# The head of qkv: two rotation deltas behind the first slots, unread matmuls between the turns, a chunk's turns one slot on

## The chip, the cores and the metric

One core of one Trainium2 chip runs the whole program. The metric is the device time in microseconds of one execution, of which the median over several is taken. TensorE does the matmuls, VectorE, ScalarE and GpSimd the rest, SyncE issues most of the DMAs; each engine runs its own instructions in order, and they wait for each other by semaphores.

## The reference

Two stages over `x` of shape (2, 1024, 288). The first rotates every token within a subspace of 64 dimensions; the second is a transformer block with 16 heads of 18 whose normalised input is scaled and shifted by the condition.

```python
U, _ = jnp.linalg.qr(P)                        # 288 x 64
R = expm(skew(silu(cond) @ W.T + b))           # 64 x 64 for each of 2 batches
z = x @ U
x = x + (z @ R - z) @ U.T                      # the rotation delta
shift, scale, gate, ... = split(silu(c) @ ada_w + ada_b, 6)
h = layernorm(x) * (1 + scale) + shift
q, k, v = h @ qkv_w + qkv_b                    # (..., 3, 16, 18)
x = x + gate * (softmax(q k^T / sqrt(18)) v @ proj_w + proj_b)
x = x + gate2 * mlp(layernorm(x) * (1 + scale2) + shift2)     # gelu, 1152 wide
```

## The kernel before

The 2048 tokens are 16 tiles of 128 (`t`), four to a chunk (`TPC` = 4, chunks n = 0 to 3). The program runs in stages: the QR, the matrix exponential and the loading of weights up to about 110 us; then qkv for all chunks (to about 196 us), attention, the projection and the MLP. The change is at the head of qkv.

Each tile first gets its rotation delta: `delta(t)`, three matmuls on TensorE (L762), and `rotated(t)` on VectorE, which adds it to X (L1428). For the first chunk ScalarE copies the sum instead. `stat(l, t)` takes mean and variance of a tile on VectorE (bn_stats L1350, bn_aggr L1352). For a chunk, `norm_var` makes one small VectorE instruction of the four variances, `norm_root` takes the root on ScalarE, `norm_scales` are five small VectorE instructions, and `source` writes the four normalised tiles (L1387). `stat` of a tile needs that tile rotated, and the variance of a chunk needs all four.

A chunk is then turned (transposed) on TensorE in three blocks of its 288 dimensions, `turn(n, (b,))` (L789), ScalarE reads each turned block twice, in fp32 and as an fp16 high half, with scale and shift (`turn_out`, L1121), and VectorE subtracts the two for the low half (`split`, L1412). The three blocks of chunks 1 to 3 use one PSUM bank (`TRB[0]`), so a turn waits for the cast of the one before (`cast_done`). Chunk 0 is done in two halves of two tiles each, "h", with banks of their own: TensorE's turns are L884, ScalarE's passes L1169 and VectorE's `split_pair(b, h)` L1451. Tiles 0 and 2 are the first half, 1 and 3 the second.

qkv runs in 48 slots `gu`, twelve to a chunk, in the order q, k, v for tiles 0, 2, 1, 3 of the chunk. One slot is seven matmuls (L862) into one of three banks. For q and k ScalarE then writes the high half (`high`, L1140) and VectorE the low half (`low`, L1473); for v ScalarE copies the values (L1132). A slot of q or k needs the low half made three slots before (`qk_low`), a slot of v the value copy (`v_copied`), since that frees the bank. Slots 0 to 5 need only the first half of chunk 0; slot 6 needs all of it (`split_done` 3), and slot 12 all of chunk 1. From slot 5 on, four in six slots also carry a `turn_heads(pr, j)` on TensorE (eight transposes, L814), followed by `heads_out`, a copy on ScalarE for even j (L1153) and on VectorE for odd j (L1416).

The order of each engine's work is written out by hand in loops over `gu`. `TURN_AT[n]` gives the slots m of chunk n in which the blocks of chunk n + 1 are turned, cast and split, ahead of the slot's own qkv; TensorE, ScalarE and VectorE all read it. `DELTA_AT[n]` gives the slots of the deltas of chunk n + 2. A slot on TensorE is: turn, qkv, turn_heads, delta. On VectorE it is: split, low half, other work of the slot, heads_out, rotated. At slot 0 the other work is the rest of chunk 1's statistics and `norm_var(1)`, at slot 1 `norm_scales(1)`, at slots 2 and 3 `source(1, ...)`, two tiles each. On ScalarE `norm_root(1)` stands behind the high half of slot 1.

Ahead of slot 0 TensorE runs the turns of both halves of chunk 0, then deltas 6 and 7, then seven (`WARM`) matmuls of 512 columns into bank 6 that nobody reads (L890). Delta t waits until VectorE has added delta t - 2, whose bank it uses.

Of the kernel before, what the change touches and what calls it, by code (L numbers as in the profile page):

```python
# [16 lines left out]
P = 128  # L17
NT = B * T // P
CH = 512
NCH = B * T // CH  # L20
TPC = CH // P
# [10 lines left out]
def build(nc, x, c, pmat, wskew, bskew, qkv_w, qkv_b, proj_w, proj_b, fc1_w, fc1_b, fc2_w, fc2_b, ada_w, ada_b, out):  # L32
    with ExitStack() as ctx:
# [7 lines left out]
        bank = [psum[:, i, :] for i in range(8)]  # L41
# [26 lines left out]
        WQ = sb("WQ", [P, 5, 3 * D], F16)  # L68
# [119 lines left out]
        fill_ready, fill_done = sem("fill_ready"), sem("fill_done")  # L188
# [4 lines left out]
        delta_ready, x_rot = sem("delta_ready"), sem("x_rot")  # L193
# [77 lines left out]


        TURN1_AT = {2 * NCH: (3, 5, 7), 2 * NCH + 1: (5, 7, 8), 2 * NCH + 2: (3, 5, 7)}
        TURN_AT = ((5, 6, 7), (2, 4, 6), (2, 4, 6), ())
        DELTA_AT = ((4, 5, 6, 7), (1, 3, 5, 7))
        FC2_AT = (2, 4, 6, 8)

# [32 lines left out]
        GATE_BANK = [bank[1], bank[6], bank[5], bank[6]]  # L310
        EXP_TABLE_AT = 2 * NQ + 1
        NSLOT = NQ * NCH + 3
        WARM = 7

        def unit(gu):

# [3 lines left out]
        def turn_at(gu):  # L320

            pr, j = divmod(gu - 5, 6)
            return (pr, j) if 0 <= pr < 2 * NCH and j < 4 else None
# [246 lines left out]
        def _(pe):  # L570
            def clock(out, left, cols):

                pe.matmul(out[:, 0:cols], left, left[:, 0:1].broadcast_to([P, cols]), start=True, stop=True)
# [176 lines left out]
            def delta(t, parts=slice(0, 3)):  # L750

                if t == TPC:
                    pe.wait_ge(bn_s, 2 * TPC)
                if t >= TPC:
                    pe.wait_ge(x_rot, max(t - 1, TPC))
                b, a = divmod(t, 8)
                g = slice(R * b, R * b + R)
                out = XB[t] if t < TPC else FILL[t % 2]
                for z, r in ((0, 0), (1, 0), (0, 1))[parts]:
                    if t == 0 and r:  # L760
                        pe.wait_ge(rot_sb, 4)
                    mm = pe.matmul(out[:, 0:D], ZS[g, z, P * a:P * a + P], ROT[g, r, :], start=t >= TPC and z + r == 0, stop=r == 1)  # L762
                    if r:
                        mm.then_inc(delta_ready, 1)
# [76 lines left out]
            def qkv(gu):  # L841
                n, i, a, w = unit(gu)
                if gu == 6:
                    pe.wait_ge(split_done, 3)
                if gu % NQ == 0:
                    if n:
                        pe.wait_ge(split_done, 3 * n + 2)
                    else:
                        pe.wait_ge(ahead_split, 2)
                        pe.wait_ge(weights, 2)  # L850
                        pe.wait_ge(ht_ones, 2)
                if gu >= 3 and w == 2:
                    pe.wait_ge(v_copied, gu // 3)
                elif gu >= 3:
                    pe.wait_ge(qk_low, lows(gu - 3))
                for p_, (a_, w_, r) in enumerate(PARTS):
                    if gu % NQ == 0 and p_ == 6:
                        if n:
                            pe.wait_ge(split_done, 3 * n + 3)
                        else:  # L860
                            pe.wait_ge(ahead_split, 3)
                    mm = pe.matmul(UB[gu % 3][:, 0:D], HT[0:r, n % 2, a_, P * a:P * a + P], WQ[0:r, w_, D * w:D * w + D],  # L862
                                   start=(p_ == 0), stop=(p_ == 6))
                mm.then_inc(qk_ready, 1)
# [6 lines left out]
            for t in range(TPC, TPC + 2):  # L871
                delta(t)
                clock(PIV[1], ident[:, :], 2 * P)
            for h in range(2):
                for b in range(3):
                    r0, rows = BLK[b][0], 96 if b == 2 else P
                    if h:
                        pe.wait_ge(ahead_high, b + 1)
                    for i, j in enumerate((h, h + 2)):
                        if b == 0:  # L880
                            pe.wait_ge(xn_main, 2 * h + i + 1)
                        if b == 2:
                            pe.wait_ge(xn_ready if h else ahead_xn, 1)
                        mm = pe.transpose(TR0[b][0:rows, P * j:P * j + P], XN[:, 0, j, r0:r0 + rows], ident[:, :])  # L884
                    mm.then_inc(tr_ready if h else ahead_turned, 1)
            for t in range(TPC + 2, 2 * TPC):
                delta(t)
            pe.wait_ge(fill_done, NFILL)
            for _ in range(WARM):
                pe.matmul(bank[6], WQ[:, 0, 0:P], WQ[:, 0, 0:CH], start=True, stop=True)  # L890
            for gu in range(NSLOT):
                n, m = divmod(gu, NQ)
                if n < NCH:
                    if m in TURN_AT[n]:
                        turn(n + 1, (TURN_AT[n].index(m),))
                    qkv(gu)
                if turn_at(gu):
                    turn_heads(*turn_at(gu))
                if gu in ROWS_EARLY:
                    max_turn(ROWS_EARLY[gu])  # L900
                if gu in AHEAD:
                    maxima(AHEAD[gu])
                if n + 2 < NCH and m in DELTA_AT[n]:
                    delta(TPC * (n + 2) + DELTA_AT[n].index(m))
# [334 lines left out]
        def _(dve):  # L1239
# [105 lines left out]
            def stat(l, t):  # L1345

                idx = NT * l + t
                if t >= 2 or l:
                    dve.wait_ge(bn_s, 2 * idx - 2)
                dve.bn_stats(BN[:, t % 2, :], XB[t][:, 0:D] if t < TPC and l == 0 else X[:, t, :]).then_inc(bn_s, 1)  # L1350
                dve.wait_ge(bn_s, 2 * idx + 1)
                dve.bn_aggr(MV[:, l, t, :], BN[:, t % 2, :]).then_inc(bn_s, 1)  # L1352
# [72 lines left out]
            def rotated(t, measured=True):  # L1425

                dve.wait_ge(delta_ready, t + 1)
                dve.tensor_tensor(X[:, t, :], FILL[t % 2][:, 0:D], X[:, t, :], ALU.add).then_inc(x_rot, 1)  # L1428
                if not measured:
                    return  # L1430
                dve.wait_ge(x_rot, t)
                if t % TPC:
                    stat(0, t - 1)
                if t % TPC == TPC - 1:
                    dve.wait_ge(x_rot, t + 1)
                    stat(0, t)
# [10 lines left out]
            def split_pair(b, h):  # L1447
                dve.wait_ge(ahead_high if h == 0 else cast_done, b + 1)
                dve.wait_ge(ahead_full if h == 0 else t32_ready, b + 1)
                rows = slice(32, 64) if b == 2 else slice(0, P)  # L1450
                dve.tensor_tensor(pair(HT[rows, 0, 4 if b == 2 else 2 + b, :], h), pair(T32[rows, b % 2, :], h),  # L1451
                                  pair(HT[rows, 0, 4 if b == 2 else b, :], h), ALU.subtract).then_inc(ahead_split if h == 0 else split_done, 1)
# [3 lines left out]
            split_pair(1, 0)  # L1456
            split_pair(2, 0)
            split_pair(0, 1)
            rotated(TPC + 2, False)
            split_pair(1, 1)  # L1460
            split_pair(2, 1)
            rotated(TPC + 3, False)
            dve.wait_ge(x_rot, TPC + 3)
            stat(0, TPC + 1)
            def low(gu):
                n, i, a, w = unit(gu)
                if w == 2:
# [9 lines left out]
            for gu in range(NSLOT):  # L1477
                n, m = divmod(gu, NQ)
                if n < NCH:
                    if m in TURN_AT[n]:  # L1480
                        split(n + 1, (TURN_AT[n].index(m),))
                    low(gu)
                if gu == 0:
                    dve.wait_ge(x_rot, 2 * TPC)
                    stat(0, TPC + 2)
                    stat(0, TPC + 3)
                    norm_var(1)
                if gu == 1:
                    norm_scales(1)
                if gu in (2, 3):  # L1490
                    source(1, 0, (range(0, 2), range(2, 4))[gu - 2])
                if turn_at(gu) and turn_at(gu)[1] % 2:
                    heads_out(*turn_at(gu))
                if gu in AHEAD:
                    maximum(AHEAD[gu])
                if n + 2 < NCH and m in DELTA_AT[n]:
                    rotated(TPC * (n + 2) + DELTA_AT[n].index(m))
                if n + 2 < NCH:
                    if m == 2 * TPC:
                        norm_var(n + 2)  # L1500
                    if m == 2 * TPC + 2:
                        norm_scales(n + 2)
                    if m in (2 * TPC + 2, 2 * TPC + 3):
                        source(n + 2, 0, (range(0, 2), range(2, 4))[m % 2])
# [124 lines left out]
```

## Time and profile before

| | |
|---|---|
| median of 3 runs | 381.06 us (379.57 to 381.27) |
| the profiled execution | 380.86 us, of which the span is 379.0 us |
| TensorE busy | 365.1 us, 96% |
| VectorE, ScalarE, GpSimd busy | 264.8, 198.0, 169.9 us |
| instructions | 10097 |
| granted clock of TensorE, mean | 1.00 |

The span goes from the first to the last instruction in the trace; the time of the execution holds what lies around it too. All rows come from this one execution. Engines in the rows: PE is TensorE, PEld its weight load (which overlaps the matmuls), DVE is VectorE, ACT ScalarE, POOL GpSimd, SP SyncE. Two instructions of one engine can overlap in the timeline, as the second starts while the first drains; what counts for the pace is the distance from start to start.

### The profile page before, as it was taken

To read this page: it belongs to the slowest core of one execution; us is meant where nothing else is said; L and a number is where in the kernel's file an instruction comes from. 1 tells how busy PE (TensorE), PEld (TensorE's weight loads), DVE (VectorE), ACT (ScalarE), POOL (GpSimd) and SP (SyncE) were. 2 spreads that over 40 slices of the span, in tenths; PEclk is the share of its full clock that TensorE was granted. 3 is DMA by queue.
4 is the path that set the end of the run, shared out by engine and by line. 5 is a ranking of instruction groups with operands and counts; after the bars stand their busy time and mean duration, and the time that the engine had idled before them with its cause. 6 is when DMAs were issued, how large, how long until landed. Compare 5 with 4: busy or idle time off the path is not lost.

```text
span 379.0 us, 10097 instructions
## 1 busy us (share of the span) xinstructions
PE 365.1 (96%) x3995; PEld 241.3 (64%) x3995; DVE 264.8 (70%) x774; ACT 198.0 (52%) x400; POOL 169.9 (45%) x216
## 2 busy tenths in 40 slices
PE   8999999999997999999999999998999999999996
PEld 3565545566654677778876666786555666665674
DVE  1488897567767888897774445878997775663642
ACT  3236643453327688797678777667753522511100
POOL 5009999998510116766399991156000101100220
PEclk9999999999999999999999999999999999999999
DMA  5999400010000013334142031000000000000011
GB/s 156 278 342 292 137 3 4 1 19 3 2 1 2 16 33 64 69 61 72 46 75 30 2 50 22 2 0 2 0 2 16 17 31 18 16 33 16 18 47 48
DMA packets 11250, 19.35 MB, mean 51 GB/s; under 512 B 4347, under 2 KB 8031, under 8 KB 11076
## 3 DMA queue, kind: packets, MB, share of 16 engines
q1 hardware_dynamic: 7874, 13.96, 12.3%
q0 software_dynamic: 3328, 4.73, 6.7%
q8 instruction: 32, 0.52, 0.6%
q14 instruction: 16, 0.13, 0.1%
HBM read 13.88 MB, written 4.73 MB: 49 GB/s over the span
## 4 chain that ended last, share of the span: by engine, by line
PE 78%; DVE 11%; ACT 6%; issue 3%; ACTq 0%; DVEq 0%
PE psum L1009 14%; PE psum L1025 14%; PE psum L862 10%; PE psum L579 5%; PE psum L936 4%; PE psum L814 3%; PE psum L789 3%; ACT big L1192 2%; PE psum L987 2%; PE psum L679 2%; DVE scratch L1305 2%; PE psum L950 2%; PE psum L919 2%; PE psum L635 2%; DVE big L1264 2%
## 5 line engine op out<-in xcount | busy, mean ns | idle before, releaser
L1009 PE MATMUL psum<-scratch,W 128*128 128x512 f16 (+1 forms) x252 | 57.9, 379 | 0.0
L1025 PE MATMUL psum<-W,big 128*128 128x288 f16 x432 | 55.1, 286 | 0.0
L1233 ACT ACTIVATE big<-psum 128x512 f32<-128x512 f32 x36 | 21.3, 597 | 57.3 <-PE psum L1009 52.3
L567 POOL TENSOR_TENSOR X<-X,scratch 128x288 f32<-128x288 f32 x16 | 13.5, 855 | 83.6 <-DVE big L1580 83.6
L1025 PEld LDWEIGHTS psum<-W,big 128*128 128x128 f16 x432 | 42.2, 98 | 12.9
L862 PE MATMUL psum<-WQ,scratch 128*128 128x288 f16 (+1 forms) x336 | 47.6, 286 | 0.4 <-DVE stage L1473 0.4
L1009 PEld LDWEIGHTS psum<-scratch,W 128*128 128x128 f16 (+1 forms) x252 | 24.7, 98 | 25.6
L862 PEld LDWEIGHTS psum<-WQ,scratch 128*128 128x128 f16 (+1 forms) x336 | 31.3, 98 | 8.4 <-DVE stage L1473 0.7
L1192 ACT ACTIVATE big<-psum 128x1024 f32<-128x1024 f32 x32 | 31.3, 1024 | 7.9 <-PE psum L919 7.8
L1578 DVE TENSOR_SCALAR big<-big 128x512 f16<-128x512 f32 x36 | 15.6, 434 | 26.9 <-ACT big L1233 26.8
L1079 ACT ACTIVATE scratch<-psum,scratch 64x65 f32<-64x65 f32 x63 | 19.5, 309 | 26.6 <-DVE scratch L1305 26.6
L579 PE MATMUL psum<-ident 128*128 128x512 f16 x89 | 32.3, 411 | 0.0
L1121 ACT ACTIVATE scratch<-psum,MOD 128x512 f32<-128x512 f32 (+3 forms) x42 | 30.2, 773 | 3.0 <-PE psum L789 2.7
L429 POOL DMA_DIRECT2D value_rows<-scratch x16 | 10.0, 627 | 46.7 <-ACT scratch L1132 46.7
L439 POOL DMA_DIRECT2D big<-value_rows x48 | 30.3, 646 | 0.4 <-POOL scratch L557 0.3
L1140 ACT ACTIVATE stage<-psum 128x576 f16<-128x576 f32 x32 | 20.8, 650 | 12.5 <-PE psum L862 12.2
L1580 DVE SCALAR_TENSOR_TENSOR big<-big 128x512 f16<-128x512 f32 x36 | 26.3, 732 | 1.2
L1076 ACT ACTIVATE scratch<-scratch 64x1 f32<-64x1 f32 x63 | 12.8, 203 | 26.9 <-DVE scratch L1300 26.2
L562 POOL TENSOR_TENSOR X<-X,big 128x288 f32<-128x288 f32 x16 | 13.0, 825 | 23.6 <-ACT big L1204 23.2
L1531 DVE COPY WQ<-psum 128x512 f32<-128x512 f32 x15 | 9.7, 686 | 18.8 <-PE psum L936 18.8
L1300 DVE RECIPROCAL scratch<-psum 128x1 f32<-128x1 f32 (+1 forms) x65 | 10.9, 167 | 16.9 <-PE psum L691 14.6
L683 PE MATMUL psum<-scratch,ident 64*64 64x65 f32 x128 | 21.6, 251 | 0.9 <-DVE scratch L1305 0.3
(223 smaller groups left out, 784.1 us busy)
## 6 DMA issues: line engine op xcount, KB each, us to landing
X<-in_x_dram SPq DMA_DIRECT2D x4, 576.0 KB, 14.9
value_rows<-scratch POOLq DMA_DIRECT2D x16, 144.0 KB, 3.0
out_dram<-big SPq DMA_DIRECT2D x16, 144.0 KB, 1.7
big<-in_L_cond_W_dram SPq DMA_DIRECT2D x1, 2268.0 KB
big<-in_L_cond_ada_w_dram SPq DMA_DIRECT2D x2, 864.0 KB, 18.1
big<-value_rows POOLq DMA_DIRECT2D x48, 36.0 KB, 2.4
stage<-in_L_cond_fc_w_dram SPq DMA_DIRECT2D x1, 1296.0 KB, 19.1
big<-in_L_cond_fc_w_dram SPq DMA_DIRECT2D x1, 1152.0 KB
```

Of the source, the lines that this page charges most:

```text
L439: pool.dma_start(VGS[w % 6].rearrange("p (g d) -> p g d", d=32)[at:R * (m // 4) + R:4, :, 0:DH], src).then_inc(v_in[w], 16)
L579: pe.matmul(out, ones16[:, 0:P], ones16[:, 1:2].broadcast_to([P, CH]), start=True, stop=True)
L683: pe.matmul(PIV[k % 2][UPPER, 0:R + 1], ident[UPPER, k:k + 1].broadcast_to([R, R]), GA[UPPER, k:R + k + 1], start=True, stop=True).then_in ...
L862: mm = pe.matmul(UB[gu % 3][:, 0:D], HT[0:r, n % 2, a_, P * a:P * a + P], WQ[0:r, w_, D * w:D * w + D], start=(p_ == 0), stop=(p_ == 6))
L1009: mm = pe.matmul(FB[idx % 3], W1[0:r, w_, P * m:P * m + P], HT[0:r, n % 2, a_, :], start=(p_ == 0), stop=(p_ == 6))
L1025: mm = pe.matmul(YB[t % 2][:, 0:D], g[:, a_, f, cols], W2[:, w_, f, :], start=(f == 0 and a_ + w_ == 0), stop=(f == NF - 1 and w_ == 1))
L1079: act.activation(ROWS[LOWER, k % 4, :], PIV[k % 2][UPPER, 0:R + 1], ACT.Copy, scale=RHO[:, k:k + 1]).then_inc(row_ready, 1)
L1121: act.activation(dst, src, ACT.Identity, scale=MOD[0:rows, 2 * l + 1, b, batch:batch + 1], bias=MOD[0:rows, 2 * l, b, batch:batch + 1]).th ...
L1140: act.mul(dst[:, :, 0:2, :] if w else dst[:, :, 0:3:2, :], src.unsqueeze(2).broadcast_to([P, H, 2, DH]), QSCALE / (FINE * FINE)).then_inc( ...
L1192: act.activation(E[:, s_ % 2, :, :], (psum[:, 0:2, :], psum[:, 3:5, :], psum[:, 5:7, :])[score_pair(s_)], ACT.Exp, scale=DH ** -0.5 / (QSC ...
L1233: act.activation(G32[:, idx % 2, :], FB[idx % 3], ACT.Gelu, scale=1.0 / (FINE * FINE)).then_inc(gelu_sb, 1)
L1580: dve.scalar_tensor_tensor(out=GT[c_ % 2][:, 1, m, :], in0=G32[:, idx % 2, :], scalar=FINE, in1=GT[c_ % 2][:, 0, m, :], op0=ALU.mult, op1= ...
```

## The change

Five edits, all at the head of qkv:

1. Deltas 6 and 7 on TensorE move from ahead of slot 0 to behind the qkv of slot 0 and of slot 1.
2. The seven unread matmuls ahead of slot 0 go. Three of the same kind stand between the turns of the two halves of chunk 0, and two each behind the first and the second turn of the second half; the wait for `fill_done` moves with the first three.
3. On VectorE `split_pair(1, 1)` goes ahead of `rotated(6)`.
4. `stat` of tile 5 moves from ahead of the low half of slot 0 to behind it, in front of the statistics of tiles 6 and 7.
5. The turns, casts and splits of chunk 1 go from slots 5, 6, 7 to slots 6, 7, 8.

```diff
--- before.py
+++ after.py
@@ -271,7 +271,7 @@
 
 
         TURN1_AT = {2 * NCH: (3, 5, 7), 2 * NCH + 1: (5, 7, 8), 2 * NCH + 2: (3, 5, 7)}
-        TURN_AT = ((5, 6, 7), (2, 4, 6), (2, 4, 6), ())
+        TURN_AT = ((6, 7, 8), (2, 4, 6), (2, 4, 6), ())
         DELTA_AT = ((4, 5, 6, 7), (1, 3, 5, 7))
         FC2_AT = (2, 4, 6, 8)
 
@@ -310,7 +310,6 @@
         GATE_BANK = [bank[1], bank[6], bank[5], bank[6]]
         EXP_TABLE_AT = 2 * NQ + 1
         NSLOT = NQ * NCH + 3
-        WARM = 7
 
         def unit(gu):
 
@@ -871,6 +870,11 @@
             for t in range(TPC, TPC + 2):
                 delta(t)
                 clock(PIV[1], ident[:, :], 2 * P)
+            def warm(n):
+
+                for _ in range(n):
+                    pe.matmul(bank[6], WQ[:, 0, 0:P], WQ[:, 0, 0:CH], start=True, stop=True)
+
             for h in range(2):
                 for b in range(3):
                     r0, rows = BLK[b][0], 96 if b == 2 else P
@@ -883,17 +887,19 @@
                             pe.wait_ge(xn_ready if h else ahead_xn, 1)
                         mm = pe.transpose(TR0[b][0:rows, P * j:P * j + P], XN[:, 0, j, r0:r0 + rows], ident[:, :])
                     mm.then_inc(tr_ready if h else ahead_turned, 1)
-            for t in range(TPC + 2, 2 * TPC):
-                delta(t)
-            pe.wait_ge(fill_done, NFILL)
-            for _ in range(WARM):
-                pe.matmul(bank[6], WQ[:, 0, 0:P], WQ[:, 0, 0:CH], start=True, stop=True)
+                    if h and b < 2:
+                        warm(2)
+                if h == 0:
+                    pe.wait_ge(fill_done, NFILL)
+                    warm(3)
             for gu in range(NSLOT):
                 n, m = divmod(gu, NQ)
                 if n < NCH:
                     if m in TURN_AT[n]:
                         turn(n + 1, (TURN_AT[n].index(m),))
                     qkv(gu)
+                if gu < 2:
+                    delta(TPC + 2 + gu)
                 if turn_at(gu):
                     turn_heads(*turn_at(gu))
                 if gu in ROWS_EARLY:
@@ -1456,12 +1462,10 @@
             split_pair(1, 0)
             split_pair(2, 0)
             split_pair(0, 1)
+            split_pair(1, 1)
             rotated(TPC + 2, False)
-            split_pair(1, 1)
             split_pair(2, 1)
             rotated(TPC + 3, False)
-            dve.wait_ge(x_rot, TPC + 3)
-            stat(0, TPC + 1)
             def low(gu):
                 n, i, a, w = unit(gu)
                 if w == 2:
@@ -1482,6 +1486,7 @@
                     low(gu)
                 if gu == 0:
                     dve.wait_ge(x_rot, 2 * TPC)
+                    stat(0, TPC + 1)
                     stat(0, TPC + 2)
                     stat(0, TPC + 3)
                     norm_var(1)
```

## Rows read from the trace of the kernel before

**Rows 1.** The page: busy times, granted clock in 40 slices, the chain by engine.

```profile
PE 365.1 (96%) x3995; PEld 241.3 (64%) x3995; DVE 264.8 (70%) x774; ACT 198.0 (52%) x400; POOL 169.9 (45%) x216
...
PEclk9999999999999999999999999999999999999999
...
PE 78%; DVE 11%; ACT 6%; issue 3%; ACTq 0%; DVEq 0%
```

**Rows 2.** The chain of waits, 105 to 150 us: start, length, what.

```profile
120.50 0.84 PE psum L762 x6
121.34 1.62 PE psum L890 x7
...
129.89 0.86 PE psum L862 x7
130.75 0.45 PE psum L814 x8
131.19 0.47 PE psum L762 x3
131.67 0.58 PE psum L789 x4
...
137.82 2.58 PE psum L862 x21
```

**Rows 3.** Timeline of TensorE: start, busy, engine, line, what, [idle before <-releaser].

```profile
118.28 0.44 PE L884 MATMUL psum<-ident,scratch 128*128 128x128 f32 x2 [0.68 <-ACT scratch L1169]
...
126.76 1.03 PE L862 MATMUL psum<-WQ,scratch 128*128 128x288 f16 x7 [0.35 <-DVE stage L1473]
...
128.20 0.65 PE L789 MATMUL psum<-ident,scratch 128*128 128x128 f32 x2
...
129.22 0.67 PE L789 MATMUL psum<-ident,scratch 128*128 128x128 f32 x2 [0.37 <-DVE scratch L1387]
...
131.60 0.66 PE L789 MATMUL psum<-ident,scratch 128*128 128x128 f32 x4
```

**Rows 4.** Timeline of ScalarE over the same stretch.

```profile
117.20 5.55 ACT L1169 ACTIVATE scratch<-psum,MOD 128x256 f32<-128x256 f32 x12 [2.16 <-PE psum L884]
...
123.86 0.65 ACT L1140 ACTIVATE stage<-psum 128x576 f16<-128x576 f32 x1 [1.11 <-PE psum L862]
...
126.49 0.39 ACT L1132 ACTIVATE scratch<-psum 128x288 f32<-128x288 f32 x1
...
129.93 1.45 ACT L1121 ACTIVATE scratch<-psum,MOD 128x512 f32<-128x512 f32 x2 [1.44 <-PE psum L789]
...
131.56 1.02 ACT L1153 COPY big<-psum 128x1024 f16<-128x1024 f16 x1
```

**Rows 5.** Timeline of VectorE over the same stretch.

```profile
122.78 0.42 DVE L1451 TENSOR_TENSOR scratch<-scratch 32x256 f16<-32x256 f32 x1 [0.48 <-ACT scratch L1169]
...
123.23 0.46 DVE L1428 TENSOR_TENSOR X<-psum,X 128x288 f32<-128x288 f32 x1
123.60 0.45 DVE L1350 BATCH_NORM_STATS2 BN<-X 128x6 f32<-128x288 f32 x1
...
124.54 0.46 DVE L1473 SCALAR_TENSOR_TENSOR stage<-psum,stage 128x288 f16<-128x288 f32 x1 [0.27 <-ACT stage L1140]
...
124.92 0.45 DVE L1350 BATCH_NORM_STATS2 BN<-X 128x6 f32<-128x288 f32 x1
...
125.50 0.43 DVE L1350 BATCH_NORM_STATS2 BN<-X 128x6 f32<-128x288 f32 x1
...
126.25 0.45 DVE L1473 SCALAR_TENSOR_TENSOR stage<-psum,stage 128x288 f16<-128x288 f32 x1
...
128.39 0.44 DVE L1473 SCALAR_TENSOR_TENSOR stage<-psum,stage 128x288 f16<-128x288 f32 x1
...
128.75 0.75 DVE L1387 TENSOR_SCALAR scratch<-X,MV,ST 128x288 f32<-128x288 f32 x2
```

## The prediction

> **What bounds the kernel now.** I read the page first [rows 1]. TensorE is busy for 96% of the span and the chain that ended last lies on it for 78%, and the granted clock is at its full level in every slice. So time is won here by taking idle or useless time out of TensorE's stream, provided that nothing else ends later. Next I read the chain of waits through the head of qkv [rows 2], then the timeline of the three engines over the same stretch [rows 3 to 5].
>
> The reader should see three losses on TensorE there.
>
> - **The unread matmuls.** Seven matmuls that nobody reads stand on the chain for 1.62 us, just ahead of slot 0's qkv [rows 2].
> - **The wait of slot 4.** Its qkv needs slot 1's low half, and starts 0.35 us late at 126.76 [rows 3]. That low half (126.25, 0.45 us long) stands on VectorE behind the whole chain low half of slot 0, stat of tile 6, stat of tile 7, variance [rows 5].
> - **The turn of slot 5.** TensorE reaches it at 128.20, and VectorE ends the last normalised tile only at 128.75 + 0.75 = 129.50 [rows 3, 5]. Without a wait a turn moves the chain on by 0.58. The turn of slot 6 starts at 131.67 on the chain and the next qkv follows at 132.25. On the timeline that turn stands at 131.60, 0.07 earlier [rows 3]; with the same 0.07 the first turn is at 128.27 on the chain, and the qkv would follow at 128.85. It follows at 129.89 [rows 2]: 1.04 us lost.
>
> From 129.89 on TensorE is full. The work from there to 137.82 is four qkv of 0.86, four turn_heads of 0.45, three deltas of 0.47 and two turns of 0.58, in sum 7.81 us, against 7.93 us measured [rows 2]. What is gained ahead of that point is therefore kept only if ScalarE and VectorE hand on as early.
>
> **The change, part by part.**
>
> *Unread matmuls.* There are seven before and seven after: three between the halves, two behind each of the second half's first two turns. One costs 1.62/7 = 0.23 us [rows 2]. The first turn of the second half waited 0.68 us for ScalarE's cast [rows 3], and three of them take 0.69. The two later turns start in step with the casts, some 0.9 us apart, since ScalarE runs 12 passes in 5.55 us [rows 4]; a turn takes 0.34 to 0.44 of that, so 0.46 hides. Cost: nothing to 0.1 us. Were the cover gone, it would be paid in slots 0 to 3, which have over a microsecond to spare, as shown next.
>
> *The two deltas.* Deltas 6 and 7 took 0.84 us ahead of slot 0 [rows 2] and now take 2 x 0.47 behind slots 0 and 1. The qkv of slot 0 can then start when the last turn of the second half ends, at 120.50 [rows 2]: VectorE's first-half splits run in step with ScalarE's first six passes, which are over near 120.0 [rows 4]. I take qkv 0 at 120.50 on the chain instead of 122.96, which is 2.46 us earlier. Then delta 6 at 121.4, qkv 1 at 121.8, delta 7 at 122.7 (ended 123.25), qkv 2 at 123.2. This lead does not last, because VectorE sets what follows.
>
> *VectorE's order.* split_pair(1, 1) now stands ahead of rotated(6), whose delta ends near 121.9; both fit ahead of the last split at 122.78, which hangs on ScalarE's last pass (117.20 + 5.55 = 122.75) and does not move [rows 4, 5]. Then, with the start-to-start pitches of the same instructions:
>
> - rotated(7) at 123.28 (before 123.23 [rows 5]), since its delta ends at 123.25.
> - The low half of slot 0 follows 0.37 later, as stat of tile 5 did (123.60), at 123.65. Its high half is ready: ScalarE is free at 122.75 and the pass takes 0.65, to 123.42 [rows 4]. Before it was 124.54 [rows 5].
> - stat of tile 5 at 124.03, 0.38 behind. It has moved from ahead of the low half to behind it, and costs 0.58, the pitch from tile 6 to tile 7 (124.92 to 125.50) [rows 5].
> - stat of tile 6 at 124.61, and the low half of slot 1 1.33 later (126.25 - 124.92 [rows 5]), at 125.94.
>
> So slot 1's low half comes at 125.94 for 126.25: 0.31 us. Slot 4's qkv moves by just that, from 126.76 to 126.45. Of the 2.46 us of lead, 2.15 go into a new stall: slot 3 waits for slot 0's low half (to 124.1), ends near 125.1, and TensorE stands idle for about 1.3 us.
>
> *The turns one slot on.* Slot 4 and delta 8 took 128.20 - 126.76 = 1.44 us [rows 3] and now end at 126.45 + 1.44 = 127.9, where the turn stood. Slot 5's qkv now runs first (to 128.8; its bank is free, as slot 2's value copy of 0.39 at 126.49 moves to 126.2 [rows 4]), then turn_heads and delta 9, to 129.7. turn_heads needs slot 3's low half: 128.39 + 0.44 less 0.31 is 128.52, with 0.2 us to spare. The turn needs the last normalised tile: 129.50 less 0.31 is 129.19, with 0.5 us to spare [rows 5]. The 1.04 us of the first turn thus goes away. Were the cover gone, each tenth that VectorE is late past this would come back as a tenth.
>
> *The casts of chunk 1.* All three turns use one bank, so each turn waits until ScalarE has read the one before twice. Such a pair takes 1.45 us, a copy of turned heads 1.02 [rows 4]. The turn ends at 130.3. ScalarE's head copy starts when turn_heads ends at 129.3 and takes until 130.3, so the casts run to about 131.8. TensorE meanwhile does qkv, turn_heads and delta, 0.86 + 0.45 + 0.47 = 1.78, and is at the next turn at 132.0. That leaves 0.2 us to spare in each of the two such places, or up to 0.5 us lost if ScalarE slips by a few tenths in both. Chunk 1's last split comes near 137.8; its reader is slot 12, near 139.4, so that is no bound.
>
> **Sum.** 0.31 + 1.04, and the 0.12 that was missing between 7.81 and 7.93, of which I count 0.1: 1.45 us. The lower bound is 0.31 + 1.04 less 0.5 for the casts, less 0.1 for unread matmuls that don't hide, so about 0.75. The upper bound is 1.45 and what further small waits go in slots 6 to 11, which by the same pitches is at most 0.4, so about 1.85. Behind slot 12 nothing in the diff differs. TensorE is the chain there and the others wait for it, so I carry the gain to the end at its full size. The profiled execution took 380.86 us (span 379.0), so 379.4. The median of the three runs shown is 381.06, 0.2 higher, which gives 379.6. I say 379.5. No change and a change of 0.5% (1.9 us) are about what a measurement of this kernel can tell apart, so the likeliest outcome is a gain below that line.
>
> **A rule weighed.** The trace shows full clock over the whole head, 12 fp32 transposes and their idle times included [rows 1]. The Trainium skill, TensorE: Matmul & The Clock Gate, Part 4 (PE-mode transpose), says that transposes don't count as activity towards the full clock. By that rule the unread matmuls between the turns would protect the clock, and by the row there is nothing to protect: neither adds to the sum.
>
> **The rivals.**
>
> 1. *ScalarE takes part of it back.* Casts and head copies collide in slots 6 to 8 and TensorE waits at the second and third turn. For it: 0.2 us of room. Against it: before, the casts of the first turn ended at 129.93 + 1.45 = 131.38 and TensorE came at 131.60 [rows 3, 4], with as little room. It gives 0.5 to 0.9 us of gain, 380.2.
> 2. *More goes than I count.* The new stall at slot 4 is shorter, since rotated(7) and the stats run closer than the pitches say, or waits of 0.1 us in slots 6 to 11 vanish too. It gives 2.0 to 2.4 us, 378.7. Against it: every link up to slot 1's low half is VectorE's own back-to-back work.
> 3. *The change does nothing.* The first turn's wait only moves: if normalised tiles of chunk 1 came 1 us later than I have them, or if turn_heads 0 held slot 5 up, the 1.04 would stay. It gives 0.3 us, 380.7. Against it: 0.5 and 0.2 us of room.
> 4. *Slower: the clock falls in the new stall.* Between slot 3 and slot 4 TensorE is idle for 1.3 us, longer than any wait among [rows 3], and the granted clock could drop to its lower level. Work then takes twice its time. It decides against the change once more than 1.45 us of work runs at half clock; if the 5 us behind the stall did, the time would be 379.5 + 5 = 384.5. Against it: shorter waits (0.68 in [rows 3]) left the clock full, and the head is now otherwise fuller.
>
> **How the numbers follow.** Forecast 0.6, rival 1 0.13, rival 2 0.13, rival 3 0.08, rival 4 0.06. Rivals 1 and 3 are within 0.5%. Of the forecast, with what two medians scatter (the three runs lie between 379.57 and 381.27), a tenth or so reads as faster than 0.5%; with rival 2 that makes 0.2 faster. Rival 4, and a little of rival 3's scatter, makes 0.07 slower. The rest, 0.73, is the same. The range goes from 378.4 (rival 2 with its upper end) to 381.0 (rival 3 with some scatter) and leaves out the clock.
>
> **What would show it.** In the changed profile the first qkv starts near 120.5 and no unread matmul stands ahead of it; slot 4's qkv starts near 126.45 behind an idle time of about 1.3 us that ends with VectorE's low half; the first turn of chunk 1 runs near 129.7 without a wait; and slot 9 starts near 136.4 for 137.8. Wrong would be: a wait on ScalarE's casts at the turns of slots 7 and 8, a granted clock under 1.00 behind the stall, or a gain at slot 12 that is gone at the first scores.

## The result, and the profile after

The changed kernel takes 377.35 us (median of 6 executions), the kernel before 381.01; the ratio is 0.9915, 95% interval 0.9891 to 0.9939. By the ratio that is 3.2 us less, where 1.5 was forecast, and the time lies under the stated range. The profiled execution took 377.93 us with a span of 376.1. Executions that ran disturbed, several per cent longer at a lower clock, are left out of all ratios and counts below (one of the six here), and so are the profiles of x3 and x5, which fell on such ones.

The page of the changed kernel, in the lines of [rows 1]:

```profile
PE 362.2 (96%) x3995; PEld 239.4 (64%) x3995; DVE 264.8 (70%) x774; ACT 197.8 (53%) x400; POOL 169.6 (45%) x216
...
PEclk9999999999999999999999999999999999999999
...
PE 76%; DVE 13%; ACT 6%; issue 4%; DVEq 0%; ACTq 0%
```

A digit 9 stands for 90% or more. The mean clock of this execution is 0.995, and for some three microseconds, from 45 to 49 us, it is down at about 0.50, well ahead of the head of qkv, without a mark in that row. Time from and to, then busy times by engine, and behind them the granted clock:

```profile
46.00:48.00 2.00, 2.00 (x13) 0.84 (x11) 0.92 (x5) 0.71 (x2) 2.00 (x1) 0.50 0.03 8
```

Timeline of TensorE at the head of qkv after the change (columns as in [rows 3]); L888 are chunk 0's turns, L876 the unread matmuls, L861 qkv, L788 chunk 1's turns, L813 turn_heads:

```profile
114.83 0.82 PE L888 MATMUL psum<-ident,scratch 128*128 128x128 f32 x6
...
116.33 0.44 PE L888 MATMUL psum<-ident,scratch 128*128 128x128 f32 x2
116.60 0.59 PE L876 MATMUL psum<-WQ 128*128 128x512 f16 x2
117.24 0.44 PE L888 MATMUL psum<-ident,scratch 128*128 128x128 f32 x2
...
118.39 1.02 PE L861 MATMUL psum<-WQ,scratch 128*128 128x288 f16 x7
```

```profile
124.50 1.03 PE L861 MATMUL psum<-WQ,scratch 128*128 128x288 f16 x7 [1.24 <-DVE stage L1477]
...
127.82 0.66 PE L788 MATMUL psum<-ident,scratch 128*128 128x128 f32 x4
...
130.19 0.66 PE L788 MATMUL psum<-ident,scratch 128*128 128x128 f32 x4
...
134.34 2.75 PE L861 MATMUL psum<-WQ,scratch 128*128 128x288 f16 x21
...
137.16 0.62 PE L813 MATMUL psum<-order,stage 128*128 128x128 f16 x8
```

Times are compared from the first turn of chunk 0, which stands at 114.83 here and at 116.78 before. Seen from there, the first qkv starts 2.46 us sooner (118.39; 122.80 in the timeline before). Slot 4's qkv starts 0.31 us sooner than in [rows 3], behind a wait of 1.24 us. Chunk 1's first turn at 127.82 has no wait, where [rows 3] has one in the middle of it. VectorE, in the lines of [rows 5], shows rotated(7), the low half of slot 0, stat of tile 5 behind it, and the low half of slot 1 that ends the wait:

```profile
121.35 0.46 DVE L1434 TENSOR_TENSOR X<-psum,X 128x288 f32<-128x288 f32 x1
121.73 0.45 DVE L1477 SCALAR_TENSOR_TENSOR stage<-psum,stage 128x288 f16<-128x288 f32 x1
122.09 0.45 DVE L1356 BATCH_NORM_STATS2 BN<-X 128x6 f32<-128x288 f32 x1
...
123.99 0.45 DVE L1477 SCALAR_TENSOR_TENSOR stage<-psum,stage 128x288 f16<-128x288 f32 x1
```

The first turn, slot 0, slot 9 and slot 11 of the kernel before, to set against 114.83, 118.39, 134.34 and 137.16:

```profile
116.78 0.82 PE L884 MATMUL psum<-ident,scratch 128*128 128x128 f32 x6
...
122.80 3.61 PE L862 MATMUL psum<-WQ,scratch 128*128 128x288 f16 x28
...
137.66 2.75 PE L862 MATMUL psum<-WQ,scratch 128*128 128x288 f16 x21
...
140.36 0.62 PE L814 MATMUL psum<-order,stage 128*128 128x128 f16 x8
```

Slot 9: 137.66 - 116.78 = 20.88 us before, 134.34 - 114.83 = 19.51 after, 1.37 less. At slot 11 it is 1.25 less, since TensorE waits 0.12 us longer for the low half. That is all the head gives in these two profiles, and it is near the 1.45 of the sum. But the span is 2.9 us shorter. The first turn itself comes 1.95 us sooner, in code that the change doesn't touch. The reason is at the very start. Unread matmuls of 512 columns, before and then after:

```profile
8.44 1.03 PE L579 MATMUL psum<-ident 128*128 128x512 f16 x2
...
13.43 1.04 PE L579 MATMUL psum<-ident 128*128 128x512 f16 x2
...
15.23 0.61 PE L579 MATMUL psum<-ident 128*128 128x512 f16 x1
```

```profile
6.77 0.61 PE L578 MATMUL psum<-ident 128*128 128x512 f16 x2
...
7.90 0.61 PE L578 MATMUL psum<-ident 128*128 128x512 f16 x2
...
10.74 0.61 PE L578 MATMUL psum<-ident 128*128 128x512 f16 x2
```

A pair takes 1.03 us up to about 15 us in the profile of before, and 0.61 from 6.8 us on in that of the changed kernel. So TensorE ran at its lower level for some 10 us longer in that execution of before. The granted clock in [rows 1] shows nothing of it, the durations do. So either the one profile of before was not typical, or something in the program decides this. That is what the first experiments ask.

### The profile page after: what moved, and what is told of

It is laid out like the page before. It is cut to its first block, busy times and chain, and to the rows that moved or that the text cites. A ratio compares the mean times of both kernels' runs of the same rounds, so it can differ in the third digit from the quotient of the medians.

```text
span 376.1 us, 10097 instructions
## 1 busy us (share of the span) xinstructions
PE 362.2 (96%) x3995; PEld 239.4 (64%) x3995; DVE 264.8 (70%) x774; ACT 197.8 (53%) x400; POOL 169.6 (45%) x216
## 4 chain that ended last, share of the span: by engine, by line
PE 76%; DVE 13%; ACT 6%; issue 4%; DVEq 0%; ACTq 0%
PE psum L1015 14%; PE psum L1031 14%; PE psum L861 8%; PE psum L578 4%; PE psum L942 4%; PE psum L813 3%; PE psum L788 3%; ACT big L1198 2%; PE psum L993 2%; PE psum L678 2%; PE psum L956 2%; PE psum L925 2%; DVE scratch L1311 2%; PE psum L690 2%; PE psum L634 2%
## 5 line engine op out<-in xcount | busy, mean ns | idle before, releaser
L861 PE MATMUL psum<-WQ,scratch 128*128 128x288 f16 (+1 forms) x336 | 48.0, 287 | 1.2 <-DVE stage L1477 1.2
L861 PEld LDWEIGHTS psum<-WQ,scratch 128*128 128x128 f16 (+1 forms) x336 | 31.0, 98 | 9.6 <-DVE stage L1477 1.8
L1583 DVE TENSOR_SCALAR big<-big 128x512 f16<-128x512 f32 x36 | 15.6, 435 | 26.8 <-ACT big L1239 26.8
L578 PE MATMUL psum<-ident 128*128 128x512 f16 x89 | 30.8, 392 | 0.0
L1585 DVE SCALAR_TENSOR_TENSOR big<-big 128x512 f16<-128x512 f32 x36 | 26.3, 732 | 1.2
```

Source lines behind the costliest of these rows:

```text
L578: pe.matmul(out, ones16[:, 0:P], ones16[:, 1:2].broadcast_to([P, CH]), start=True, stop=True)
L1585: dve.scalar_tensor_tensor(out=GT[c_ % 2][:, 1, m, :], in0=G32[:, idx % 2, :], scalar=FINE, in1=GT[c_ % 2][:, 0, m, :], op0=ALU.mult, op1= ...
```

## The experiments

The measure in the profiles is the distance from chunk 0's first turn to the first maxima (slot 21) and to the end of the span. The source view gives the starts; for the second profile of before:

```profile
L884 PE MATMUL psum<-ident,scratch x12: 272/273/330, 113.6 to 117.0; 128*128 128x128 f32 x8, 128*96 128x128 f32 x4
```

```profile
L830 PE MATMUL psum<-big x512: 186/193/213, 154.8 to 201.4; 62*64 62x64 f16 x171
```

| kernel | first turn at | to first maxima | to end of span | ratio to before, interval |
|---|---|---|---|---|
| before, first profile | 116.8 | 39.6 | 262.2 | |
| before again (x1) | 113.6 | 41.2 | 263.9 | 1.000 (0.998 to 1.002) |
| changed | 114.8 | 38.4 | 261.3 | 0.9915 (0.989 to 0.994) |
| changed again (x2) | 114.0 | 38.4 | 261.0 | 0.991 (0.989 to 0.993) |
| changed again (x12) | 116.7 | 38.4 | 261.6 | 0.994 (0.991 to 0.997) |
| turns alone (x3) | | | | 0.997 (0.995 to 0.998) |
| turns alone (x8) | 116.7 | 38.7 | 261.3 | 0.999 (0.997 to 1.001) |
| all but the turns (x4) | 114.0 | 40.4 | 263.1 | 0.994 (0.992 to 0.997) |
| unread moved alone (x5) | | | | 0.9935 (0.991 to 0.996) |
| unread moved alone (x9) | 113.8 | 39.2 | 261.9 | 0.995 (0.992 to 0.998) |
| changed, no unread (x6) | 114.7 | 38.4 | 261.0 | 0.994 (0.992 to 0.997) |
| before, no unread (x10) | 113.5 | 39.3 | 262.0 | 0.9925 (0.989 to 0.996) |
| low half first (x7) | 113.7 | 38.3 | 261.3 | 0.992 (0.989 to 0.995) |
| the same, mended (x11) | 113.8 | 37.8 | 260.7 | 0.9895 (0.986 to 0.993) |

**Before again (x1)**, no edit.

> The kernel before, unchanged. Its first profile shows TensorE's early matmuls at half rate until about 15 us (a pair of 512 columns takes 1.04 us) and the last step ahead of the turns, the first turn of chunk 0, at 116.94 us; the changed kernel's shows full rate from about 5 us, and its first turn at 114.99. Theory A (the early clock rises at another time from execution to execution, whatever the edit): in this profile or among its timed runs there are executions near 377.5 as well, and the ratio to the kernel before is 1.000. Theory B (it belongs to the program): all runs lie between 379.5 and 381.5, and this profile again shows half rate until about 15 us.

Its profile has the early rise, with the first turn 3.2 us sooner, and then loses 1.6 us between the turns and slot 0. Windows of that profile (the first busy time is TensorE's) and its chain:

```profile
114.00:116.00 2.00, 0.85 (x7) 0.36 (x5) 1.83 (x6) 2.00 (x5) 0.00 (x0) 1.00 0.00 0
116.00:118.00 2.00, 1.55 (x10) 0.87 (x10) 1.37 (x5) 2.00 (x5) 0.00 (x0) 0.94 0.00 0
118.00:120.00 2.00, 2.00 (x6) 0.59 (x5) 1.40 (x4) 1.55 (x4) 0.00 (x0) 0.50 0.00 0
120.00:122.00 2.00, 2.00 (x11) 1.07 (x10) 1.01 (x3) 0.00 (x0) 0.00 (x0) 0.71 0.00 0
```

```profile
117.31 1.08 PE psum L762 x6
118.39 3.01 PE psum L890 x7
```

TensorE is busy for 0.85 of 2 us between the turns, and the granted clock falls to 0.50, that is from 2.4 to 1.2 GHz, in the third stretch. The two deltas take 1.08 us for 0.84 and the seven unread matmuls 3.01 for 1.62 [rows 2]: 1.63 us, which is the loss. The Trainium skill, TensorE: Matmul & The Clock Gate, Part 4 (PE-mode transpose), says that transposes don't count as activity. This trace agrees in that the fall comes behind a stretch whose only work is transposes, though it cannot separate them from the waits between them, and the same turns and waits left the clock full in the first profile of before and in x8.

So an execution has two things that vary. One is a late rise at the start, worth 3.2 us. The other is a fall behind the turns, worth 1.6 to 1.7 us, and the mean granted clock of an execution tells of a fall, though not of its place: one fall makes about 0.995. Of 77 executions of before in the experiments 63 have a mean of 0.990 to 0.996, and 51 of these took 378.7 to 380.1 us, the other twelve 380.8 to 382.2. Of the 14 without a fall one took 377.51 us and the rest 380.7 to 381.8, the time of a late rise. So the two do not vary independently: in before an execution without a fall is nearly always one with the late rise. The first profile of before, 380.86 us at 1.00 with no fall, is of this rarer kind. Theory A holds for the rise, which came early in this profile of the unchanged kernel. Its executions near 377.5 were one in 77, since the fall takes part of the time back.

**The changed kernel again (x2, x12)**, no edit.

> The changed kernel, unchanged. Theory A: a ratio nearer to 0.997, since only the 1.2 us gained between the first turn and slot 14 belong to the edit, and single executions on both sides of 378. Theory B: 0.991 again and an early rise again.

> The changed kernel a third time. Of its 11 undisturbed executions so far none lies over 378.2 us, while before has some at 381 whose matmuls run at half rate until 15 us, 3.2 us later at the first turn. If that late rise is chance and independent of the edit, one or more executions of this kernel lie near 379.6 at a mean clock of 1.00. If it is tied to the program, none does, and the ratio is 0.991 again.

In x2 the ratio is 0.991 again, so theory A as I wrote it there missed: the rise is chance, but the fall is not, and it goes away with the edit. The windows of x2 at the turns and behind them:

```profile
114.00:116.00 2.00, 1.97 (x14) 1.21 (x12) 1.83 (x7) 1.58 (x4) 0.00 (x0) 1.00 0.00 0
...
118.00:120.00 2.00, 2.00 (x16) 1.08 (x15) 1.22 (x4) 2.00 (x6) 0.00 (x0) 1.00 0.00 0
```

Of 17 executions of the changed kernel 15 have a mean of 0.999 or 1.000, and 11 took 376.3 to 376.8 us. The fall of the one in the first profile (mean 0.995) lies between 45 and 49 us, not in the head, and its first turn stands at 114.8 for 114.0 in x2. x12 then caught the late rise in the changed kernel, with the first turn at 116.7 and 380.0 us:

```profile
8.45 1.03 PE L578 MATMUL psum<-ident 128*128 128x512 f16 x2
...
13.43 1.04 PE L578 MATMUL psum<-ident 128*128 128x512 f16 x2
```

So the late rise occurs in both kernels. The ratio of x12, 0.994, is what such a mixture does to a measurement of six executions.

**The turns alone (x3, x8).**

```diff
-        TURN_AT = ((5, 6, 7), (2, 4, 6), (2, 4, 6), ())
+        TURN_AT = ((6, 7, 8), (2, 4, 6), (2, 4, 6), ())
```

> The kernel before with chunk 1's turns, casts and splits in slots 6, 7, 8 alone. Measured from the first turn of chunk 0 to chunk 2's first turn in slot 14, which takes 27.1 us before and 25.9 after. My theory: the 1.04 us of the first turn's wait goes here alone, so 26.1. Rival (the wait only moves to slot 3's low half or the casts, as long as the first half's work is late): 27.0 or more. Total 1.0 us under before, if the early clock is the same.

> The kernel before with chunk 1's turns one slot on, once more, for an undisturbed profile. From the first turn to the first maxima: 38.6 to 38.8 if the granted clock stays at 1.00 behind the turns, 40.2 to 40.4 if it falls there as in the second profile of before. If the new order itself lets TensorE wait elsewhere, more than that.

At full clock the first maxima come at 38.7, as expected: 0.9 of the 1.04 us. Chunk 2's first turn, the measure expected for x3, comes at 26.3 us for 26.1. In x3 ten executions at 0.995 took 378.1 to 380.1 us, nine of them under 379.2, where before takes 379.5. The ratio of x8, 0.999, hides this, as five of its nine executions took 379.7 us or more, the profiled one with the late rise. The turn's wait goes with this edit alone; the low mean clock stays.

**All but the turns (x4)**: the changed kernel with `TURN_AT[0] = (5, 6, 7)`.

> The changed kernel with chunk 1's turns back in slots 5, 6, 7. My theory: slot 4 starts 0.3 us earlier than before behind a stall of about 1.3 us, and the first turn's wait on VectorE's normalised tiles stays, so from the first turn of chunk 0 to chunk 2's first turn it is 26.8 us, 0.3 less than before. Rival (the two deltas bring more than the turns): 26.3 or less.

The profile gives 40.4, more than before, and 28.0 us to chunk 2's first turn, where 26.8 was expected. The clock fell, but at another place, behind the new stall at slot 4 and the first turn's wait. TensorE's timeline and windows:

```profile
123.65 1.03 PE L861 MATMUL psum<-WQ,scratch 128*128 128x288 f16 x7 [1.23 <-DVE stage L1477]
...
126.11 0.81 PE L788 MATMUL psum<-ident,scratch 128*128 128x128 f32 x2 [0.37 <-DVE scratch L1393]
```

```profile
122.00:124.00 2.00, 0.77 (x7) 0.40 (x5) 1.83 (x9) 0.73 (x3) 0.00 (x0) 1.00 0.00 0
...
126.00:128.00 2.00, 1.89 (x8) 1.21 (x9) 1.42 (x5) 1.04 (x2) 0.00 (x0) 0.50 0.16 58
```

This is my rival 4, at its place, in a kernel where the turn's wait still follows the stall. Its price is 1.2 us: slot 9's qkv starts 21.80 us behind the first turn, where 20.88 less the 0.31 of slot 4 is 20.57.

```profile
135.78 2.75 PE L861 MATMUL psum<-WQ,scratch 128*128 128x288 f16 x21
```

Four other executions took 377.4 to 379.0 at 1.00.

**The unread matmuls alone (x5, x9)**: before, with the seven moved into the waits between the turns, deltas 6 and 7 left ahead of slot 0.

```diff
                     mm.then_inc(tr_ready if h else ahead_turned, 1)
+                    if h and b < 2:
+                        warm(2)
+                if h == 0:
+                    pe.wait_ge(fill_done, NFILL)
+                    warm(3)
             for t in range(TPC + 2, 2 * TPC):
                 delta(t)
-            pe.wait_ge(fill_done, NFILL)
-            for _ in range(WARM):
-                pe.matmul(bank[6], ...)
```

> The kernel before with its seven unread matmuls moved between the turns of chunk 0 (three, two and two) and nothing else; deltas 6 and 7 stay ahead of slot 0. Measured from chunk 0's first turn to the first score maxima of qkv: 39.6 us in the blind profile of before, 41.2 in its second one, where the granted clock is 0.50 from 118 to 121 us, and 38.4 in the changed kernel. Theory C (the unread matmuls in the waits between the turns keep the clock up, and that is worth 1.6 us in the executions in which it falls): no stretch under 1.00 behind the turns in the profile, 39.0 to 39.6, and a ratio to before of 0.993 to 0.996. Rival D (they only take the place of the seven, and the clock falls or not by chance): again a stretch at 0.50 in profile or runs, ratio 0.997 to 1.000.

> Once more the kernel before with its seven unread matmuls between the turns of chunk 0 and nothing else, for an undisturbed profile. Theory C: granted clock 1.00 behind the turns, and 39.1 to 39.3 us from chunk 0's first turn to the first maxima (39.6 before, less 0.4, since low halves and statistics of the head start sooner), near 377.4 us. Rival D: a stretch at 0.50 and 40.5 or more.

Theory C. No execution of 13 has a mean under 0.998, where before has 63 of 77, and nine of them took 377.2 to 377.7 us: about 2.1 us under before's 379.5. In the two microseconds from 115 on, TensorE of x1 is busy for 0.99 and that of x9 for 1.93, and the clock stays:

```profile
115.00:117.00 2.00, 1.93 (x10) 0.73 (x8) 1.77 (x6) 2.00 (x6) 0.00 (x0) 1.00 0.00 0
117.00:119.00 2.00, 1.98 (x15) 1.26 (x15) 1.35 (x4) 2.00 (x6) 0.00 (x0) 1.00 0.00 0
```

**No unread matmuls (x6, x10)**: both `warm` calls struck out of the changed kernel, and `WARM = 0` in before.

> The changed kernel without any unread matmul between the turns (none at all in the head of qkv). My blind forecast says they cost and bring nothing: 38.4 us from the first turn to the first maxima and the ratio of the changed kernel, 0.991. Theory C: the granted clock falls to 0.50 for about 3 us behind the turns as in the second profile of before, slots 0 to 3 run at half rate and deltas 6 and 7 come late, 39.4 to 40.0 us, ratio 0.994 to 0.997.

> The kernel before with WARM = 0: the waits between the turns of chunk 0 stay empty and the seven unread matmuls ahead of slot 0 are gone. Theory C says that the clock falls because of the empty waits, so that the seven behind them protect nothing: most executions still show a mean clock near 0.995, and the time is 0.3 to 1.2 us under before, since slot 0 starts sooner. Rival (the seven ahead of slot 0 shorten the stretch at half clock): slower than before, 380.5 or more.

The profile of x6 came out at 38.4, as my forecast has it, with the clock full in the head: its mean of 0.995 is of a fall at 45 to 49 us, as in the first profile of the changed kernel. Of its ten executions five have means of 0.991 to 0.995 and took 377.4 to 378.2, where the changed kernel has two of 17, and the ratio is 0.994 against 0.991. The three at 0.999 or 1.00 that took 376.4 to 376.6 are as fast as the changed kernel; the other two, at 1.00, took 379.4 and 379.7, the time of a late rise. No profile caught a fall in the head of x6, so that the others of the five have theirs there is not shown. In x10, with the waits empty and nothing behind them, the clock falls as before,

```profile
115.00:117.00 2.00, 1.07 (x6) 0.55 (x6) 1.86 (x6) 2.00 (x5) 0.00 (x0) 1.00 0.00 0
117.00:119.00 2.00, 2.00 (x11) 1.00 (x10) 1.39 (x4) 2.00 (x6) 0.00 (x0) 0.62 0.04 8
119.00:121.00 2.00, 2.00 (x11) 1.26 (x10) 1.43 (x6) 1.11 (x3) 0.00 (x0) 0.53 0.00 0
```

and the three executions took 377.3 to 377.6, some 2.1 us under 379.5, more than the 0.3 to 1.2 expected. The seven ahead of slot 0 protected nothing; at half clock they cost 3.01 us.

That is also a rival for the gain of x9. Leaving the seven out keeps the fall and brings as much, in the three executions there are, as moving them, which removes it: 39.3 us to the first maxima against 39.2. Most of the price of the fall in before, 1.39 of 1.63 us, was thus the unread matmuls themselves, which ran through it. That the clock stays up when the waits are filled is shown; that the filling and not the removal saved the time in before is not.

**The low half first (x7, x11)**, to take away the stall at slot 4. The edits, shortened, with comments added here:

```diff
-        TURN_AT = ((6, 7, 8), ...
+        TURN_AT = ((7, 8, 9), ...
-                if gu == 0:            # VectorE: stat 5, 6, 7 and norm_var(1)
+                if gu == 1:
-                if gu == 1:            # VectorE: norm_scales(1)
+                if gu == 3:
-                if gu in (2, 3):       # VectorE: source(1, ...)
+                if gu in (3, 4):
-                if gu == 1:            # ScalarE: norm_root(1)
+                if gu == 3:
```

> The changed kernel, with VectorE's low half of slot 1 ahead of the statistics of tiles 5 to 7 and chunk 1's variance; ScalarE's root and VectorE's scales follow slot 3's halves, the normalised tiles stand at slots 3 and 4, and chunk 1's turns at slots 7, 8, 9. It takes away the wait of 1.24 us at slot 4. If that wait is what is left of the head: 37.2 to 37.5 us from the first turn to the first maxima and a ratio of 0.987 to 0.989. Rival (the statistics are the bound wherever they stand, so TensorE waits at the turns of slots 7 to 9, or slot 12 waits for the last split): 38.2 or more.

The rival came: the stall is gone, and the time comes back in three waits:

```profile
127.18 0.54 PE L761 MATMUL psum<-big 64*128 64x288 f16 x3 [0.39 <-DVE X L1434]
...
132.64 0.64 PE L788 MATMUL psum<-ident,scratch 128*96 128x128 f32 x4 [0.66 <-ACT scratch L1127]
...
136.02 0.62 PE L813 MATMUL psum<-order,stage 128*128 128x128 f16 x8 [0.16 <-DVE stage L1477]
```

x11 puts `rotated(8)` ahead of `source(1, range(2, 4))` in slot 4 and ScalarE's copy of slot 7's heads behind the high half of slot 8.

> The kernel with slot 1's low half first (x7), in which TensorE waited 0.39 us for VectorE's rotated(8) at slot 6 and 0.66 us for ScalarE's casts at slot 9's turn. Now rotated(8) stands ahead of the last two normalised tiles, and ScalarE copies the heads of slot 7 behind slot 8's casts. If these two waits are what gave the 1.24 us back: 37.4 to 37.7 us from the first turn to the first maxima (38.3 in x7) and a ratio to before of 0.987 to 0.989. If another wait comes in their place, 38.2 or more and 0.991.

0.5 us of it is kept at the first maxima (37.8), where 0.6 to 0.9 was expected; a wait of 0.51 us for VectorE's low half grew at slot 11:

```profile
131.81 0.64 PE L788 MATMUL psum<-ident,scratch 128*96 128x128 f32 x4 [0.23 <-ACT scratch L1127]
...
135.54 0.62 PE L813 MATMUL psum<-order,stage 128*128 128x128 f16 x8 [0.51 <-DVE stage L1479]
```

Its executions took 375.8 to 376.8 us, its ratio is 0.9895. It has the least time of all kernels here, but the intervals don't tell it from the changed kernel.

## Why the prediction was wrong

- **The part that failed is "A rule weighed"**, with its last sentence: there is nothing to protect, neither adds to the sum. It rested on one execution, at full clock. In 63 of 77 executions of before the mean clock tells of a fall, and both profiles that caught one in the head (x1, x10) have it behind the turns. The waits of 0.68 us and less, which rival 4 called harmless, are what it falls behind. The term put at nothing was worth 1.6 us in such an execution: the seven unread matmuls took 3.01 us for 1.62 and the two deltas 1.08 for 0.84 (x1), and both moving the seven (x9) and leaving them out (x10) won it. In the changed kernel both are done at once. What the filling adds there rests on x6 alone, where the three executions at full clock took 376.4 to 376.6 and the four with a low mean and no profile 377.8 to 378.2, with falls at a place that is not known.
- **The baseline was not typical.** The sum was taken off 380.86, an execution with the late rise and no fall. The usual one of before is near 379.5 with a fall, the usual one of the changed kernel near 376.4. These differ by 3.1 us: 1.2 from the head at equal clock (39.6 to 38.4), 1.6 from the fall (41.2 to 39.6), and 0.3 is left without a cause. Chance had a part in the 3.2 us first measured: four of the six executions of before took 381.0 to 381.3 us, as with a late rise, and none of the changed kernel's five took over 378.2. The two profiles show it: there is no fall in either head, the head gives 1.25 us, and the first turn comes 1.95 us sooner by the early rise, less what the fall at 46 us took.
- **The row of the clock was read for more than it shows.** Its nines stand for 90% or more, and the changed kernel's row has only nines too, with a fall at 46 us. For the execution in [rows 1] the reading was true, by its mean of 1.00; it said nothing of others.
- **Unread matmuls at no cost: right.** The second turn of the second half starts 2.41 us behind the first turn in both profiles (117.24, and 119.19 in the timeline before).
- **The two deltas: right.** 2.46 us of lead at slot 0, as forecast, 0.31 at slot 4 for 0.31, and a stall of 1.24 for 1.3.
- **The turns: right in kind, 0.9 for 1.04.** x8 has it alone, and nothing waited for the casts, so rival 1 did not come.
- **The sum of the head: 1.2 for 1.45.** It was 1.37 at slot 9. The missing part is a longer wait for the low half at slot 11, where I expected small waits to go.
- **Rival 4 was a true mechanism**, seen in x4 but in none of the changed kernel's profiles. Rival 2 was nearest in time (378.7), but not in its reason: the stall was as long as the pitches say. Rival 3 did not occur.

Open: what decides whether the clock rises late at the start, and why the fall misses some executions. The profiles of kernels with empty waits show only a pattern: the clock fell where the first turn stood at 113.5 and 113.6 us (x10, x1), and stayed full where it stood at 114.7, 116.7 and 116.8 (x6, x8, before).

## What to carry to other kernels

A profile is one execution. Ahead of a forecast, set its total and mean clock against the other executions, and look at the duration of one known matmul at several places. Short waits of TensorE in a row can cost more than their length, and matmuls that nobody reads, put behind them, only lengthen the slow stretch: inside the waits they kept the clock up in 13 executions of 13.

## What the runs showed of the hardware

- The granted clock fell to 0.50 for some 3 us behind waits of only 0.68, 0.47 and 0.45 us between short transposes (x1), and behind a single one of 1.23 followed by 0.37 (x4). Waits of 0.68, 0.48 and 0.45 at the same place left it at 1.00 in the first profile of before.
- At the start the granted clock reads 1.00 while a pair of 512-column matmuls takes 1.03 us, against 0.61 later. The rise came by about 7 us in nine of twelve profiles and near 15 us in three (before, x8, x12), for 3.2 us of time.
